# A graph layer with a mixture of experts: the first chunk made three tiles with its last pieces split, two pieces of vector work moved

### What is the reference?

```python
x = x + (adj @ (layernorm(x) @ W) + bias)            # x (3327, 256), adj (3327, 3327), dense float32
h = layernorm(x)
scores = softmax(h @ gate.T)                         # 8 experts, the best two of each row
y = sum over the two: score * (silu(h @ w1.T) * (h @ w3.T)) @ w2.T      # hidden 768
x = x + y + (silu(h @ sw1.T) * (h @ sw3.T)) @ sw2.T                     # shared expert, hidden 1536
```

### What does the change do?

Chunk 0 has three tiles, and the second three-tile chunk (chunk 5) has four. The first eight pieces of chunk 0 stay whole; its last five are split like those of later chunks, in loops that stand behind the loop that normalises all rows. The rows of pieces 0 to 7 are split later, at steps 11 to 18. `low_z` stands behind the second piece of a chunk instead of the first. In the extra unit the next job's rows (`high_x`, `low_x`) are split at steps 0 and 1 instead of 3 and 4, and the three bites of weights at steps 2 to 4 instead of 1 to 3.

```diff
-FIRST = (0, 4, 8, 12, 16, 20, 23, 26)
+FIRST = (0, 3, 7, 11, 15, 19, 23, 26)
-WHOLE = tuple(range(PIECES))
-SPLIT_STEP = {u: u + 3 for u in WHOLE}
+WHOLE = tuple(range(8))
+SPLIT_STEP = {u: PIECES - 2 + max(u, 2 * u - 1) - max(0, u - 1) for u in WHOLE}
 def rows_split_at(step):
-    return [u for u in range(PIECES) if SPLIT_STEP.get(u, u) == step]
+    return [u for u in reversed(range(PIECES)) if SPLIT_STEP.get(u, u) == step]
...
                 norm(u)
                 if u + 1 < PIECES:
                     deviation(u + 1)
+            for u in range(len(WHOLE), PIECES):
                 for v in rows_split_at(u):
                     high_xn(v)
+                high_adj(u)
...
-                    if m == TURN and i + 1 < JOBS:
+                    if m == (0 if i == HALF_2 - 1 else TURN) and i + 1 < JOBS:
                         high_x(i + 1)
-                    if i == HALF_2 - 1 and 1 <= m <= SUB:
-                        high_bite(BLOCKS - 1, m - 1)
+                    if i == HALF_2 - 1 and 2 <= m < 2 + SUB:
+                        high_bite(BLOCKS - 1, m - 2)
...
                     inverse(u + 1)
+            for u in range(len(WHOLE), PIECES):
                 for v in rows_split_at(u):
                     low_xn(v)
+                low_adj(u)
...
-                    if r == 0:
+                    if r == 1:
                         low_z(q - 1)
...
-                    if m == TURN + 1 and i + 1 < JOBS:
+                    if m == TURN + 1 and i + 1 < JOBS and i != HALF_2 - 1:
                         low_x(i + 1)
...
-                if i == HALF_2 - 1 and 1 <= m <= SUB:
-                    low_bite(BLOCKS - 1, m - 1)
+                if i == HALF_2 - 1:
+                    if m == 1:
+                        low_x(i + 1)
+                    if 2 <= m < 2 + SUB:
+                        low_bite(BLOCKS - 1, m - 2)
```

### What did one profiled run look like?

The page is one execution under the profiler, slowest core; times in us unless marked ns, Lnnn a source line. Parts: engine busy times, 40 slices in busy tenths (PEclk is TensorE's granted clock), DMA queues, the critical chain, the costliest instruction groups (busy, mean ns, idle before and its releaser), DMA issues.

```text
span 1008.0 us, 14933 instructions
## 1 busy us (share of the span) xinstructions
PE 998.3 (99%) x5669; PEld 879.0 (87%) x5669; DVE 530.0 (53%) x1023; ACT 367.4 (36%) x612; POOL 380.5 (38%) x408
## 2 busy tenths in 40 slices
PE   9999999999999999999999999999999999999998
PEld 4478888889998888998989999998989898888898
DVE  5466575657646464444444444444444444655554
ACT  5434434334343433333333333333333333333332
POOL 0033252453462037727071625435170706533330
PEclk9999999999999999999999999999999999999999
DMA  9578878778723024422231525252322311322220
GB/s 347 151 209 240 242 214 265 247 216 252 232 109 110 2 85 145 147 90 64 89 117 58 167 72 193 69 189 61 107 79 74 110 37 33 105 63 63 63 64 32
DMA packets 56265, 131.38 MB, mean 130 GB/s; under 512 B 6048, under 2 KB 31008, under 8 KB 56192
## 3 DMA queue, kind: packets, MB, share of 16 engines
q1 hardware_dynamic: 45776, 99.59, 32.2%
q0 software_dynamic: 10416, 30.81, 8.6%
HBM read 92.11 MB, written 38.27 MB: 129 GB/s over the span
## 4 chain that ended last, share of the span: by engine, by line
PE 96%; DVE 2%; ACT 1%; issue 0%; DVEq 0%; ACTq 0%
PE bank L1375 45%; PE bank L1401 23%; PE bank L1285 18%; PE bank L1278 4%; PE bank L1304 2%; PE bank L1416 1%; DVE adj_l L889 1%; DVE zx_l L898 1%; PE bank L1320 1%; PE bank L1336 1%; PE bank L1343 1%; PE bank L1335 1%; ACT zx_h L720 0%; DVE g L1165 0%; DVE xTc_l L953 0%
## 5 line engine op out<-in xcount | busy, mean ns | idle before, releaser
L1375 PE MATMUL bank<-xTc_h,W 128*128 128x512 f32 (+2 forms) x1488 | 458.6, 370 | 0.0
L1375 PEld LDWEIGHTS bank<-xTc_h,W 128*128 128x128 f32 x1488 | 277.4, 189 | 34.2
L1375 PE MATMUL bank<-xTc_l,W 128*128 128x512 f32 (+2 forms) x744 | 275.0, 370 | 0.0
L1165 DVE TENSOR_TENSOR g<-bank,sil 128x512 f32<-128x512 f32 (+2 forms) x186 | 116.5, 626 | 267.2 <-ACT sil L797 266.8
L1401 PE MATMUL bank<-W,gT_h 128*128 128x256 f32 x1302 | 244.5, 285 | 1.6 <-DVE gT_l L1178 1.5
L797 ACT ACTIVATE sil<-bank 128x512 f32<-128x512 f32 (+2 forms) x186 | 101.6, 546 | 338.6 <-PE bank L1375 338.6
L1401 PEld LDWEIGHTS bank<-W,gT_h 128*128 128x128 f32 x1302 | 209.8, 190 | 13.7 <-DVE gT_l L1178 5.5
L1285 PE MATMUL bank<-adj_h,xn_hl 128*128 128x512 f32 (+1 forms) x624 | 187.8, 376 | 3.2 <-DVE adj_l L889 3.2
L1401 PE MATMUL bank<-W,gT_l 128*128 128x256 f32 x651 | 184.1, 283 | 0.0
L1178 DVE TENSOR_TENSOR gT_l<-g,gT_h 128x512 fp32r<-128x512 f32 (+2 forms) x185 | 136.7, 739 | 81.8 <-ACT gT_h L803 81.8
L803 ACT ACTIVATE gT_h<-g 128x512 fp32r<-128x512 f32 (+2 forms) x185 | 107.5, 581 | 133.6 <-DVE g L1165 132.5
(11 more groups left out here) (119 smaller groups left out, 642.1 us busy)
## 6 DMA issues: line engine op xcount, KB each, us to landing
adj_raw<-adj_in SPq DMA_DIRECT2D x65, 512.0 KB, 4.3
raw_w<-experts_in SPq DMA_DIRECT2D x30, 768.0 KB, 4.4
adj_raw<-adj_in SPq DMA_DIRECT2D x26, 384.0 KB, 4.1
sorted_dram<-zrow POOLq DMA_DIRECT2D x54, 128.0 KB, 4.1
sorted_dram<-zrow POOLq DMA_DIRECT2D x20, 256.0 KB, 4.6
xt<-sorted_dram SPq DMA_DIRECT2D x8, 512.0 KB, 3.9
y_dram<-y_ring SPq DMA_DIRECT2D x8, 512.0 KB, 3.8
xt<-sorted_dram SPq DMA_DIRECT2D x8, 384.0 KB, 5.2
```

The costliest lines, as they stand in the source:

```text
L1165: dve.tensor_tensor(g[b][:, 0:n * P], bank[2 * b + 1][:, 0:n * P], sil[b][:, 0:n * P], ALU.mult).then_inc(s_chunk_product, 1)
L1375: mm = pe.matmul(dst[:, 0:n * P], w, moving, start=(k == 0), stop=(k == 3 * DC - 1))
```

### What were the times without the change?

| what | value |
|---|---|
| time, median of 3 (lowest to highest) | 1009.43 us (1009.31 to 1009.44) |
| profiled execution, its own time | 1009.78 us |
| its span in the trace | 1008.0 us |
| TensorE busy / VectorE / ScalarE / GpSimd | 998.3 / 530.0 / 367.4 / 380.5 us |
| share of the chain that ended last | TensorE 96%, VectorE 2%, ScalarE 1% |
| chunk 0 on TensorE, 13 pieces | 6.75 to 51.45 us |
| start to start of a triple, 512 columns (217.31 to 217.99) | 0.68 us |
| start to start of a triple, 384 columns (262.21 to 262.73) | 0.52 us |
| granted clock of TensorE, 820 to 837 us | 1.00 |
| the same, 837 to 838, 838 to 839, 839 to 840, 840 to 841 us | 0.56, 0.50, 0.50, 0.73 |
| the same, 841 to 850 us | 1.00 |

### Did it help?

The kernel needs nearly the same time, 0.34% more.

| | before | after |
|---|---|---|
| time, median of 12 runs each (lowest to highest), us | 1009.37 (1008.92 to 1010.47) | 1012.66 (1011.52 to 1015.28) |
| ratio, 95% interval | | 1.0034 [1.0026, 1.0042] |
| profiled execution, its own time / its span, us | 1009.78 / 1008.0 | 1015.28 / 1013.4 |

The kernel became slower by 3.3 us, a third of a per cent. The profiled execution of after is the longest of its twelve, so its trace shows 5.4 us, about two more than the median.

A forecast was written before the change was run, and what follows sets the result against it. TensorE's issue and idle time was taken to set the end nearly everywhere. The terms -5 + 8.3 - 3 + 4.5 were given as about +4.5, less for overlaps: 1013 us, range 1007.5 to 1017.

The forecast's parts named there:

- for what overlaps: Whole kernel: an unsized deduction from the summed terms, about +4.5 us, before the forecast of 1013 us.
- Chunk 0 would end 5 us sooner, with an idle stretch of 6.5 us in it: Start, TensorE: split pieces wait behind normalising, 2 us added for low clock; chunk 0 ends near 46.5 instead of 51.45.
- Chunk 5, a tile wider, costs 8.3 us: Chunk 5, now four tiles: 52 triples at 0.16 us are added, or 8.3 us.
- Making the low part of a chunk's sums (`low_z`) behind the second piece takes away most of 3.2 us: Chunks' pieces: the later low_z removes most of 3.2 us of waits, entered as -3 us.
- nothing was put down for the first shared job: First shared job, now three tiles: the prediction's sum has no term for it.
- 4.5 us would be lost behind the extra unit: Job behind the extra unit: TensorE comes about 6 us sooner, but GpSimd's gathered row stays at 853.2; 4.5 us lost.
- In the extra unit little would change: End of the extra unit: the 1.46 us wait goes, but the last bite comes late; little counted.
- The strongest way to the other side: Clock holds over the first idle stretch and the gathered row costs nothing: 1005 us; chance of faster 0.17.

### Why was the prediction right in the sum and wrong in some of its steps?

The forecast was 1013 us, with a chance of 0.63 for slower; 1012.66 was measured, against 1009.37 before. The sum hit because terms that were off cancelled, and that is luck: two gains were put too low by 4.8 us together, and a loss of 6.1 us was left out. The terms also add to 4.8 us, not "about 4.5", and what was taken off "for what overlaps" to reach 1013 was not worked out.

The main cause of the slowdown is the three-tile chunk at the front. With the chunks of before and the rest of the change kept, the kernel took 1002.42 us, 10.2 us less; so the rest of the change gains 6.9 us on the kernel before. The small chunk makes the first job of each of the two shared passes too short for what other engines do beside it; that order of chunks alone, in the kernel before, took 1014.87 us, 5.6 more. Together with the split pieces it also leaves TensorE without work at the start: with four tiles these pieces met no wait, with three TensorE stood 4.54 us.

- *Chunk 0 would end 5 us sooner, with an idle stretch of 6.5 us in it.* The mechanism was right: the split pieces stood behind the whole loop of normalising. It ended 7.7 us sooner, with 4.54 us idle. The mis-sized term was the time of a pair of rows, taken as 1.96 us from the first two pairs and measured as 1.71 for the later ones. The low clock came as forecast: ten products, 31.67 to 35.02 us, ran at half pace, some 1.6 us lost where 2 were put down. With ten whole pieces instead of eight, the wait was gone and the kernel took 1006.33 us.
- *Chunk 5, a tile wider, costs 8.3 us.* Mis-sized: from the first triple of chunk 1 to the logits of chunk 5 TensorE took 239.4 us with the new chunks alone and 232.4 before, 6.9 more, and the same difference is 6.8 us (234.6 and 227.8) when the low parts are made behind the second piece in both. The term left out that chunk 0's sums have a tile less to work on inside this stretch, which is part of the difference: the products of these sums with `w_gnn`, the first half's weights, took 2.15 us instead of 2.87.
- *Making the low part of a chunk's sums (`low_z`) behind the second piece takes away most of 3.2 us.* Mis-sized: alone it gave 5.1 us. The row read was the idle time of the matmuls; the weight loads in front of them had waited 5.9 us for the same low parts, and 0.7 after.
- *The step that failed: nothing was put down for the first shared job, which now has three tiles.* The stretch with it took 6.1 us longer in the trace: waits of 1.03 and 2.51 us, a granted clock of 0.50 from 305 to 308 us, and 0.45 us for the logits of chunk 5's added tile. There VectorE made three products of rows in 3.17 us that take 1.06 alone, because GpSimd split weights beside it. With that split put behind the job the kernel took 1009.62 us, 3.0 less, and in the trace the stretch was 4.6 us shorter; some 1.9 of them are the clock, as with ten whole pieces the waits were as long, the clock held, and the stretch was 1.9 us shorter. The kernel before had some of this crowding (2.20 us for the three products) and no wait in its four-tile job; the rest of the change with four tiles left a wait of 1.06 us there.
- *4.5 us would be lost behind the extra unit.* Right in mechanism and nearly in size: 6.0 us in the profiled execution, the longest of its twelve. GpSimd's splits and gathers kept their time to 0.2 us, VectorE stood 5.32 us at the first gathered row, and TensorE waited 3.14 us. With the adds begun two steps later the kernel took 1008.65 us, 4.0 less, and the trace had none of the 6.0 us left. VectorE came to the row 3.7 us sooner, though, and not about 6.
- *In the extra unit little would change.* The wait of 1.46 us went and one of 0.38 us, for weights, came; TensorE's timeline gained 1.2 us over the routed units and the extra unit.
- *The strongest way to the other side, 1005 us, with the clock held and the gathered row free,* did not come: the clock fell, and the row cost 4.0 us. By the forecast's own terms that way gives 1006.5 us (1013 less 2 and 4.5), not 1005.

### What carries over to other kernels?

Shrinking the first piece of a pipeline also shrinks every later stage cut by the same table: look up each place where that stage's length hides work of another engine (table loads, weight splits, a gather in order behind them), and price those before the start itself. Where weight loads stand in front of matmuls, read the wait from the weight loads' row as well: here that row showed 5.9 us, the matmuls' row 3.2, and 5.1 were gained. In an engine that runs in order, an operation on late data goes behind the products that others wait for: moving the six adds of gathered rows in that job back by two steps was worth 4.0 us.

### What did the runs show of the hardware?

The same wait does not always cost the same. Behind 3.14 us without work TensorE's granted clock was 0.50 (its lower level, 1.2 GHz) from 855 to 861 us in the change, and behind 3.12 us at the same place it stayed at 1.00 (2.4 GHz) in the kernel with ten whole pieces. In the first shared job it was 0.50 from 305 to 308 us behind 2.51 us in the change, and stayed at 1.00 behind 2.50 us in the kernel with the later adds. In the kernel before it fell to 0.50 behind 1.46 us. The mean clock of a whole run goes with its span: the runs of after with 0.997 spanned 1009.7 to 1010.8 us, those with 0.993 1011.8, 1013.3 and 1013.4 us. This kernel, with more waits, also scatters more: 3.8 us between the lowest and the highest of twelve, against 1.6 before. The Trainium skill, TensorE: Matmul & The Clock Gate, section "What's actually happening", says that the clock is gated by how busy the engine has lately been; the falls behind waits agree, and why one of two like waits was spared no run here shows.

VectorE is slowed beside GpSimd. While GpSimd split weights, products of rows from SBUF took 3.17 us instead of 1.06 for three, and the subtraction of 1024 columns 1.88 instead of 1.21. Not every operation was: in the kernel before, a low part of 512 columns took 0.72 us at 299.45 us and 1.34 at 304.45, both beside such splits. The Trainium skill, GPSIMD Engine Reference, section "Specifications", says that the two share their ways into SBUF, and that instructions of VectorE with two inputs there, or in a mode that uses both ports, contend. The trace agrees for the subtractions that were slowed, which have two such inputs (0.97 us for a low part of 384 columns beside GpSimd, 0.56 without); which mode the products ran in, no run here shows.
